# Two graph layers over one adjacency: four f32 transposes a unit in place of eight of 16 bits, and another end

### What does this kernel compute?

```python
h = jnp.maximum(_layernorm(x, axis=-1), 0.0)
# layer 0
Wh = h @ W
a1, a2 = (a[:F_OUT, 0], a[F_OUT:, 0])
e = (Wh @ a1)[:, None] + (Wh @ a2)[None, :]
e = jax.nn.leaky_relu(e, negative_slope=ALPHA)
scores = jnp.where(adj > 0, e, jnp.float32(NEG_INF))
attention = jax.nn.softmax(scores, axis=1)
x = x + jax.nn.elu(attention @ Wh)
# layer 1
h = jnp.maximum(_layernorm(x, axis=-1), 0.0)
deg = adj.sum(axis=0)
agg = jnp.einsum('ji,jd->id', adj, h)
x = x + jax.nn.relu(agg @ U.T / deg[:, None])
```

### What does the change do?

The adjacency is transposed as 32-bit words of four fp8 columns, by four f32 transposes a unit; so the masks' columns lie four bytes apart instead of two, and `below` is written with the same step. The two adds of a unit of sums become one instruction over both PSUM banks. At the end the last strip's normalization runs on the three engines as for the other strips; the units of sums of the last twelve ring slots (208 and later) are held back until the last attention unit is through, and alternate between two pairs of PSUM banks. In the last stage the vector engine does relu and division in one instruction from PSUM, and GpSimd adds x.

```diff
+HELD = (NS * NC - SLOTS) * UC
+LAST_POST = {7: 2, 13: 5, 16: 6, 18: 7}
-WORDS = UNIT // 2
-PAIRS = UNIT // 256
+QUAD = 4
+WORDS = UNIT // QUAD
...
-        pT = [psT[:, i, :].bitcast(BF16) for i in range(2)]
+        pT = [psT[:, i, :] for i in range(2)]
-        words = ring[:].bitcast(BF16)
+        words = ring[:].bitcast(F32)
...
+        def pair(v):
+
+            return psA[:, 2:4] if v >= HELD and v % 2 else psL
+
...
-                if s < NS - 1:
+                if s < NS:
                     post(s, k)
...
-                pool.tensor_tensor(x1s[:, tiles, :], x1s[:, tiles, :], columns(rzero, tiles.start, tiles.stop, D),
-                                   ALU.add).then_inc(sem("f_x1"), 1)
+                pool.wait_ge(sem("f_mean"), f + 1)
+                pool.tensor_tensor(outs[:, tiles, :], outs[:, tiles, :], x1s[:, tiles, :],
+                                   ALU.add).then_inc(sem("f_out"), 1)
...
             def add(v):
 
-                for i in range(2):
-                    ct = 2 * GT * (v % US) + GT * i
-                    dve.wait_ge(l2_done, 2 * v + i + 1)
-                    after(dve, added, 2 * (v - US) + i + 1)
-                    dve.tensor_tensor(acc[:, ct:ct + GT, :], acc[:, ct:ct + GT, :],
-                                      psL[:, i, 0:GW].rearrange("p (t w) -> p t w", w=HW),
-                                      ALU.add).then_inc(added, 1)
+                ct = 2 * GT * (v % US)
+                dve.wait_ge(l2_done, 2 * v + 2)
+                after(dve, added, 2 * (v - US) + 2)
+                held = acc[:, ct:ct + 2 * GT, :].rearrange("p (i t) w -> p i (t w)", i=2)
+                dve.tensor_tensor(held, held, pair(v)[:, :, 0:GW], ALU.add).then_inc(added, 2)
...
-                if u > LAG:
+                if LAG < u <= HELD + LAG:
                     add(u - LAG - 1)
...
+            for w in range(NU - US - HELD):
+                add(HELD + w)
+                if w in LAST_POST:
+                    post(NS - 1, LAST_POST[w])
...
-                    dve.tensor_tensor(outs[:, tiles, :], psA[:, (f - 1) % 2, :].rearrange("p (t d) -> p t d", t=8),
-                                      columns(rdeg, tiles.start, tiles.stop, D), ALU.mult).then_inc(sem("f_mean"), 1)
-                    need("f_mean", f)
-                    need("f_x1", f)
-                    dve.scalar_tensor_tensor(out=outs[:, tiles, :], in0=outs[:, tiles, :], scalar=0.0,
-                                             in1=x1s[:, tiles, :], op0=ALU.max, op1=ALU.add).then_inc(sem("f_out"), 1)
+                    dve.scalar_tensor_tensor(out=outs[:, tiles, :], in0=psA[:, (f - 1) % 2, :].rearrange("p (t d) -> p t d", t=8),
+                                             scalar=0.0, in1=columns(rdeg, tiles.start, tiles.stop, D),
+                                             op0=ALU.max, op1=ALU.mult).then_inc(sem("f_mean"), 1)
...
-                for q in range(PAIRS):
-                    for l in range(2 - q // (PAIRS - 1)):
-                        tile = 2 * PAIRS * (u % US) + 2 * q + l
-                        last = act.activation(G[:, u % GB, q, :, l], srow[:, rows], ACT.Sign,
-                                              bias=tcol[:, tile:tile + 1])
+                for l in range(QUAD - 1):
+                    tile = QUAD * (u % US) + l
+                    last = act.activation(G[:, u % GB, :, l], srow[:, rows], ACT.Sign,
+                                          bias=tcol[:, tile:tile + 1])
...
-                for q in range(PAIRS):
-                    for b in range(B):
-                        start = at + b * CHUNK // 2 + q
-                        last = pe.transpose(pT[u % 2][:, q * ROWS + b * P:q * ROWS + b * P + P],
-                                            words[:, start:start + WORDS - PAIRS + 1:PAIRS], ident[:])
+                for b in range(B):
+                    start = at + b * CHUNK // QUAD
+                    last = pe.transpose(pT[u % 2][:, b * P:b * P + P], words[:, start:start + WORDS], identf[:])
                 last.then_inc(t_ready, 1)
...
-                if u >= LAG:
+                if LAG <= u < HELD + LAG:
                     sums(u - LAG)
...
-            for v in range(NU - LAG, NU - US):
+            for v in range(HELD, NU - US):
                 sums(v)
```

More of the change, by code:

```diff
@@ L70, in build @@
         acc = sb("sums", [P, NB, HW], F32)
-        G = sb("below", [P, GB, PAIRS, ROWS, 2], I8)
-        M = sb("masks", [P, 2, 2, PAIRS * ROWS], U16)
+        G = sb("below", [P, GB, ROWS, QUAD], I8)
+        M = sb("masks", [P, 2, 2, 2 * ROWS], U16)
         att = sb("att", [P, B, 2, VW], F32)
@@ L122, in build @@
         aggT = over(8 * N + 4096, P, 2, 512)
-        rdeg, rzero = over(9 * N, P, NB), over(9 * N + 256, P, NB)
+        rdeg = over(9 * N, P, NB)
         psT = ctx.enter_context(nc.psum_tensor("psT", [P, 2, 512], F32))
@@ L151, in h_bank @@
             return psT[:, g % 4] if g % 4 < 2 else psA[:, g % 4]
+        def pair(v):
+            return psA[:, 2:4] if v >= HELD and v % 2 else psL
         def sum_bank(v, i):
-            return psA[:, 2 + i] if v >= NU - US and v % 2 == 0 else psL[:, i]
+            return pair(v)[:, i]
         block = ctx.enter_context(nc.Block())
@@ L189, in _ @@
                 sp.dma_start(xb[:], xv[s]).then_inc(sem("xb_landed"), 16)
-                if s < NS - 1:
-                    sp.wait_ge(sem("p_x1"), s + 1)
-                else:
-                    sp.wait_ge(sem("l_x1"), 1)
+                sp.wait_ge(sem("p_x1"), s + 1)
                 sp.dma_start(x1v[s], xb[:]).then_inc(sem("x1_stored"), 16)
@@ L527, in below @@
                 rows = slice(u // US * ROWS, (u // US + 1) * ROWS)
-                tile = 2 * PAIRS * (u % US) + 2 * PAIRS - 1
-                dve.tensor_scalar(G[:, u % GB, PAIRS - 1, :, 1], srow[:, rows], ntcol[:, tile:tile + 1], -1.0,
+                tile = QUAD * (u % US) + QUAD - 1
+                dve.tensor_scalar(G[:, u % GB, :, QUAD - 1], srow[:, rows], ntcol[:, tile:tile + 1], -1.0,
                                   ALU.is_lt, ALU.mult).then_inc(g_last, 1)
@@ L538, in masks @@
                 dve.tensor_tensor(M[:, u % 2, 1, :], pTw[u % 2],
-                                  G[:, u % GB].rearrange("p q i l -> p (q i l)").bitcast(U16),
+                                  G[:, u % GB].rearrange("p i l -> p (i l)").bitcast(U16),
                                   ALU.bitwise_and).then_inc(m2_ready, 1)
@@ L715, in _ @@
             for f in range(9):
                 if f < 8:
-                    for v in (NU - US + 2 * f, NU - US + 2 * f + 1):
-                        last_add(v)
+                    add(NU - US + 2 * f)
+                    add(NU - US + 2 * f + 1)
                     tiles = slice(8 * f, 8 * f + 8)
@@ L831, in _ @@
                     act.activation(beta[:], beta[:], ACT.Exp).then_inc(sem("i_beta"), 1)
-            need("h2_ready", NS - 1)
-            need("i_alpha")
-            need("i_beta")
             scaled(NS - 1)
-            need("l_mn")
-            act.activation(p3, p2[:], ACT.Exp).then_inc(sem("l_exp"), 1)
+            for k in range(US - 2, US):
+                post(NS - 2, k)
+            for k in range(8):
+                post(NS - 1, k)
             for f in range(8):
@@ L916, in transposes @@
                 n = u // UC
-                at = n % SLOTS * N // 2 + u % UC * WORDS
+                at = n % SLOTS * N // QUAD + u % UC * WORDS
                 if u % UC == 0:
@@ L937, in attend @@
                         after(pe, att_ready, 2 * B * (s - 1) + 2 * b + 2)
-                    for q in range(PAIRS):
-                        for l in range(2):
-                            tile = 2 * PAIRS * c + 2 * q + l
-                            for k in range(2):
-                                mask = M[:, u % 2, k, :].bitcast(F8).rearrange("p (q i l) -> p q i l", q=PAIRS, l=2)
-                                last = pe.matmul(psA[:, b, VW * k:VW * k + VW], mask[:, q, b * P:b * P + P, l],
-                                                 V[:, tile, VP * k:VP * k + VW],
-                                                 start=(c == 0 and q == 0 and l == 0 and k == 0),
-                                                 stop=(c == US - 1 and q == PAIRS - 1 and l == 1),
-                                                 skip_group_check=True)
+                    for l in range(QUAD):
+                        tile = QUAD * c + l
+                        for k in range(2):
+                            mask = M[:, u % 2, k, :].bitcast(F8).rearrange("p (i l) -> p i l", l=QUAD)
+                            last = pe.matmul(psA[:, b, VW * k:VW * k + VW], mask[:, b * P:b * P + P, l],
+                                             V[:, tile, VP * k:VP * k + VW],
+                                             start=(c == 0 and l == 0 and k == 0),
+                                             stop=(c == US - 1 and l == QUAD - 1),
```

(5 more changed lines are left out.)

### Where does the old version spend its time?

The page is one execution under the profiler, slowest core; times in us unless marked ns, Lnnn a source line. Parts: engine busy times, 40 slices in busy tenths (PEclk is TensorE's granted clock), DMA queues, the critical chain, the costliest instruction groups (busy, mean ns, idle before and its releaser), DMA issues.

```text
span 910.2 us, 33898 instructions
## 1 busy us (share of the span) xinstructions
PE 865.6 (95%) x14676; PEld 856.7 (94%) x14676; DVE 754.6 (83%) x1548; ACT 560.7 (62%) x992; POOL 306.7 (34%) x571
## 2 busy tenths in 40 slices
PE   5678999999999999999999999999999999999696
PEld 5578999999999999999999999999999999999685
DVE  6897878888788888888887888888888878888787
ACT  4575786766576656766576656767675766666111
POOL 3564334342241324243342314243332413232022
PEclk9689999999999999999999999999999999999998
DMA  7999999797979979797969889797969799720133
GB/s 137 146 201 108 113 112 104 79 100 76 105 79 100 100 80 98 79 98 79 104 73 104 93 89 98 79 98 79 103 74 104 83 96 104 75 30 7 43 82 70
DMA packets 52021, 83.80 MB, mean 92 GB/s; under 512 B 10464, under 2 KB 18720, under 8 KB 51616
## 3 DMA queue, kind: packets, MB, share of 16 engines
q0 software_dynamic: 33792, 67.11, 75.3%
q1 hardware_dynamic: 16880, 13.47, 5.2%
q10 hardware_dynamic: 1200, 1.05, 0.4%
HBM read 278.73 MB, written 4.23 MB: 311 GB/s over the span
## 4 chain that ended last, share of the span: by engine, by line
PE 87%; DVE 6%; issue 3%; ACT 1%; POOL 0%; DVEq 0%; ACTq 0%; POOLq 0%
PE psA L943 49%; PE psL L965 23%; PE psT L924 12%; DVE sums L711 1%; ACT below L790 1%; DVE masks L538 1%; PE psL L910 1%; DVE sums L551 0%; DVE adj_ring L730 0%; DVE V L601 0%; DVE masks L542 0%; ACT att L801 0%; POOL p L296 0%; PE psA L901 0%; DVE adj_ring L722 0%
## 5 line engine op out<-in xcount | busy, mean ns | idle before, releaser
L790 ACT ACTIVATE below<-s_rows,t_column 128x512 int8<-128x512 f32 x768 | 485.1, 721 | 81.6 <-DVE masks L538 81.6
L943 PE MATMUL psA<-V,masks 128*128 128x130 f16 x8192 | 511.6, 221 | 10.9 <-DVE masks L542 10.9
L943 PEld LDWEIGHTS psA<-V,masks 128*128 128x128 fp8e4 x8192 | 479.8, 99 | 11.9 <-issue 10.9
L551 DVE TENSOR_TENSOR sums<-sums,psL 128x258 f32<-128x258 f32 x480 | 202.4, 423 | 112.4 <-PE psL L965 104.0
L965 PE MATMUL psL<-h,adj_ring 128*128 128x129 f16 x3968 | 266.9, 221 | 7.9 <-DVE sums L551 7.6
L965 PEld LDWEIGHTS psL<-h,adj_ring 128*128 128x128 fp8e4 x3968 | 236.5, 98 | 9.8 <-DVE sums L551 9.8
L538 DVE TENSOR_TENSOR masks<-psT,below 128x1024 uint16<-128x1024 uint16 x256 | 174.8, 683 | 13.3 <-PE psT L924 10.7
L542 DVE TENSOR_TENSOR masks<-psT,masks 128x1024 uint16<-128x1024 uint16 x256 | 176.9, 691 | 8.9
L924 PE MATMUL psT<-ident,adj_ring 128*128 128x128 bf16 x2048 | 157.7, 220 | 0.0
L211 POOL DMA_DIRECT2D adj_ring<-adj x64 | 50.7, 792 | 265.7 <-PE psL L965 247.0
L529 DVE TENSOR_SCALAR below<-s_rows,neg_t_column 128x512 int8<-128x512 f32 x256 | 137.5, 537 | 0.0
(11 more groups left out here) (160 smaller groups left out, 402.8 us busy)
## 6 DMA issues: line engine op xcount, KB each, us to landing
adj_ring<-adj POOLq DMA_DIRECT2D x64, 1024.0 KB, 15.1
s_rows<-s_dram SPq DMA_DIRECT2D x2, 1536.0 KB, 18.6
xb<-x SPq DMA_DIRECT2D x16, 128.0 KB, 7.7
x_dram<-xb SPq DMA_DIRECT2D x16, 128.0 KB, 3.1
out<-adj_ring SPq DMA_DIRECT2D x8, 256.0 KB, 2.6
adj_ring<-x SPq DMA_DIRECT2D x2, 512.0 KB, 5.9
adj_ring<-x ACTq DMA_DIRECT2D x2, 512.0 KB, 6.2
s_rows<-s_dram SPq DMA_DIRECT2D x1, 768.0 KB, 8.9
```

Of the source, the lines that this page charges most:

```text
L551: dve.tensor_tensor(acc[:, ct:ct + GT, :], acc[:, ct:ct + GT, :], psL[:, i, 0:GW].rearrange("p (t w) -> p t w", w=HW), ALU.add).then_inc(a ...
L790: last = act.activation(G[:, u % GB, q, :, l], srow[:, rows], ACT.Sign, bias=tcol[:, tile:tile + 1])
L943: last = pe.matmul(psA[:, b, VW * k:VW * k + VW], mask[:, q, b * P:b * P + P, l], V[:, tile, VP * k:VP * k + VW], start=(c == 0 and q == 0 ...
```

### How long did it take before?

| | before |
|---|---|
| median of three runs | 914.61 us (910.25 to 915.15) |
| profiled execution | 912.28 us, span 910.2 us |
| TensorE busy | 865.6 us, 95% of the span |
| vector engine busy | 754.6 us, 83% |
| ScalarE busy | 560.7 us, 62% |
| GpSimd busy | 306.7 us, 34% |
| TensorE busy from 130 to 400, and 400 to 700 us | 270.00 of 270, and 300.00 of 300 us |
| TensorE busy from 870 to 890, and 890 to 910 us | 17.87 and 11.95 of 20 us |
| vector engine busy from 870 to 890, and 890 to 910 us | 18.15 and 15.59 of 20 us |

### What was predicted before the run?

TensorE's instruction order was taken to bound 130 to 820 us, the vector engine the end behind the last attention unit. Gains of 6.5 + 7 - 1, some 13 us, turn 914.6 into 901 us, 8 times in 10 within 891 to 911.

### Did it help?

The kernel needs nearly the same time, 0.29% less.

The changed kernel takes 911.2 us (907.87 to 912.55) against 913.85 us (910.25 to 915.21) measured beside it: ratio 0.9971, 95% interval 0.9961 to 0.9982. That is 0.3% faster. The prediction of 901 us, with a range of 891 to 911, missed by 10 us.

What follows compares the result with a forecast made beforehand.

Steps and rivals of the forecast that it cites:

- The end: After the last attention unit, where the vector engine sets the time: the whole gain must come from there, some 13 us.
- 6.5 + 7 - 1: Sum for the kernel's end: idle time filled, plus shorter last-stage steps, less GpSimd's add; some 13 us gained.
- the 6.5 forecast: After the last attention unit: 32 waiting units and a three-engine layer norm remove nearly all of TensorE's 6.9 us idle.
- 5.6 for 7: Last stage: steps of eight tiles fall from 4.20 to 3.25 us, 7 us over seven to eight slow steps.
- the 1 us forecast: Behind the last product: GpSimd's add costs about 1 us.
- The transposes: Attention loop: four f32 transposes take 0.45 us against 0.44 for eight 16-bit ones; 0 to 3 us either way over 256 units.
- The case in which it was to end slower: Mask weight loads, columns four bytes apart, no longer hide: 3 ns on each of 8,192, 25 us back, 926 us; slower 0.11.
- The merged adds shorten the vector engine's part of a unit, which is not the limit there.: From 130 to 820 us, where TensorE is never idle: merging shortens vector engine work that does not set the time; no gain counted.

### Why was the prediction wrong?

**The end was right in its sum and its mechanism, and less so in its terms.** It was forecast that handing the last strip's layer norm back to three engines, behind 32 held units of sums, would fill TensorE's idle time, and that GpSimd's taking the final addition of x would shorten the steps of the last stage: 6.5 + 7 - 1, some 13 us. From 850 to 870 us TensorE works 19.79 us instead of 13.10, a step takes 3.20 us instead of 4.20, and with the new end alone the kernel took 901.27 us beside 914.47 us for the kernel before: 13.2 us. Term by term, in the traces of these two kernels: TensorE's idle time between the last attention products and the first product with U fell from 8.2 to 1.2 us, 7.0 for the 6.5 forecast. The seven steps of the last stage fell from 27.96 to 22.35 us, 5.6 for 7, because the first two, of 3.20 and 3.81 us, were not as slow as the others. From the start of the last product to the end it was 6.26 us before and 6.22 after, nothing for the 1 us forecast: GpSimd's add took 1.26 us where the vector engine's last step had taken 0.69, but the last product itself took 1.16 us at a granted clock of 1.00, where before it took 1.81 at 0.60. That the sum came out so near is in part luck.

**The transposes were right.** Four f32 transposes of 128x128 hold TensorE for 0.44 us, as eight of 16 bits do; a strip of 16 units takes 50.60 us with them and 50.67 with the others, both with two adds a unit. The case in which it was to end slower, that weight loads of masks whose columns lie four bytes apart would no longer hide, did not come: the strips are no longer, and the mean of a load is 99 ns with either step.

**The step that failed: "The merged adds shorten the vector engine's part of a unit, which is not the limit there."** That is the main cause of the outcome. The merged add has less busy time, but it waits for both halves of a unit's sums, and the vector engine's next instruction, the write of signs for the fourth column tile, begins 0.33 us later in the unit (0.42 instead of 0.09 us behind the start of the attention products). At each strip's start this is too late: GpSimd has begun to issue a ring load (0.74 us) and goes on without a gap to the first add of the strip's normalization (1.12 us), and the write waits for both: 1.91 us instead of 0.52. The masks come late, and TensorE waits: the unit takes 3.70 us instead of 3.17, on thirteen strips, which makes 6.9 us. With the new end and 16-bit transposes, merged adds made it 908.62 us instead of 901.27, 7.4 us. With the 32-bit words they made it 911.2 instead of 903.75, 7.5 us (the first of these two from another series). That it is this collision and not the add's own length or its hold on the banks is shown by a run that kept merged adds and only let GpSimd wait, at each strip's start, until the signs are written: 904.55 us, and no unit with sums over 3.17 us.

The Trainium skill, in "SBUF — State Buffer" ("Who interferes with whom"), says that a vector engine instruction in a two-port mode needs a port pair that it shares with GpSimd, and that whoever issues first has the pair for the whole instruction while the other is blocked. "Advanced Engine Details and Errata" ("Mode Summary") of the Trainium skill says as well that such instructions and GpSimd's block each other. The trace agrees: the write that begins 0.03 us ahead of the issue takes 0.48 us, the one that begins 0.29 us behind it takes 1.91. In which mode the write of signs runs, no row says. The mask instructions, with one operand from PSUM, take 0.68 and 0.69 us beside GpSimd's adds, as they do alone.

**The term that was left out: what the new step of four bytes does to the writers.** The prediction, which gave the change of transposes 0 to 3 us either way, looked at TensorE's loads and not at ScalarE, which writes three of four sign tiles. The mean of its writes went from 722 to 863 ns. That is hidden where a unit takes 3.17 us, but not where a unit has no sums and takes 2.26: on strip 1, which takes 41.2 us with 32-bit words and 39.9 with 16-bit ones, and, by the new end, in the last twenty units. With two adds a unit and the new end, 32-bit words took 903.75 us, and 16-bit ones 901.27: 2.5 us.

The sum closes: 914.47 - 13.2 + 7.4 + 2.5 = 911.2 us, which is what was measured, though beside 913.85 us for the kernel before; with intervals of about 2 us on each measurement, so close a fit is also luck. The traces bear the two larger terms out where the start has no part in them. From the transposes of unit 33 to the end it is 770.2 us in the kernel before and 757.1 with the new end alone, 13.1 us less; with merged adds besides it is 764.0, 6.9 us more, and with 32-bit words besides, but two adds, 757.8, 0.7 us more than 757.1 (the 1.3 us of strip 1 lie ahead of unit 33).

What stays open is the start. GpSimd goes from a ring load's issue without a gap into its memset of 7.00 us. In the trace of the kernel before the eleventh write of signs begins 0.20 us ahead of that issue and is through in 0.48 us, and the memset keeps out the twelfth, for 4.70 us. In the changed kernel the eleventh begins inside the issue and takes 7.58 us. Without the memset the changed kernel took 905.25 us. But with only the end changed the eleventh write was caught too, for 6.62 us, and the loop got going 3.55 us later than in the kernel before. Which write is caught depends on when the vector engine comes to it: 0.20 us ahead of that issue, or 0.47 us (the changed kernel) and 1.41 us (only the end changed) behind the issue's start. Nothing measured here shows how much of these differences is due to the change, so no fixed part of the start's loss can be put down to it.

### What carries over to other kernels?

An engine that is not the limit has a timetable all the same. Before merging two instructions, look at what the second half's wait does to the start of the next one, and what other engine's work lies there; shorter busy time with a later start can be a loss. Where the vector engine works from SBUF to SBUF beside GpSimd, look in the timeline for one instruction of a group that takes several times as long as the others, and see what GpSimd runs at that time: here an ordering wait on GpSimd, which had slack, was enough to get some 6 to 7 us back. When a change alters a layout, price every writer and reader of it, not only the engine for which it was made, and price it for the stretch with the shortest period.

### What did the runs show that had not been expected?

- GpSimd's instructions without a gap between them count as one for the vector engine's write of signs that waits: cut into 16 pieces, the memset (7.60 us in all) kept one write out for 8.41 us, no less than the whole memset's 7.58. Both writes began inside the ring load's issue just ahead of the memset, and both ended 0.31 us behind the memset's end.
- A ring load's issue on GpSimd is enough to delay such a write: 0.72 us instead of 0.52, where the write began 0.30 us behind the start of the issue.
- ScalarE's write of 512 int8 with a step of four bytes instead of two goes by in 0.74 instead of 0.63 us, while the vector engine's write of the same size went only from 0.48 to 0.52.
